# The second matmul of the edge network, issued in turn on the two halves of the rows

## The diff under test

`fc2` now handles a whole group in one call, placed where its first half was. It goes through the columns of the two `hid` halves in turn, so that four matmuls run on rows 0 to 63, 64 to 127, 0 to 63, 64 to 127; `w_ps[0]` receives the tiles of the first half of the rows, `w_ps[1]` those of the second. The host puts the edges' nodes and vectors in the matching order: two tiles of each half make a group.

```diff
-            def fc2(g, u, m, b):
+            def fc2(g, u, b):
 
                 if not valid(g, GROUPS):
                     return
                 par, h = u // 2, u % 2
-                if m == 0:
-                    if h == 0:
-                        pe.wait_ge(hid_ready, b + 1)
-                    if isinstance(g, int) and g == 0:
-                        pe.wait_ge(rows_ready, NT)
+                if h == 0:
+                    pe.wait_ge(hid_ready, b + 1)
+                if isinstance(g, int) and g == 0:
+                    pe.wait_ge(rows_ready, NT)
                 if valid(g - 1, GROUPS):
-                    pe.wait_ge(prod_ready, 2 * g + m - 1)
+                    pe.wait_ge(prod_ready, 2 * g)
                 for q in range(2):
-                    cols = slice((2 * m + q) * P, (2 * m + q + 1) * P)
-                    ins = nc.tensor.matmul(w_ps[m][:, q * NFC2:(q + 1) * NFC2], hid[FE * h:FE * h + FE, par, cols],
-                                           w[FE * h:FE * h + FE, W_FC2:W_FC2 + NFC2], start=(q == 0), stop=(q == 1),
-                                           skip_group_check=True)
-                ins.then_inc(fc2_done, 1)
+                    cols = slice((2 * h + q) * P, (2 * h + q + 1) * P)
+                    for m in range(2):
+                        half = slice(FE * m, FE * m + FE)
+                        ins = nc.tensor.matmul(w_ps[m][:, q * NFC2:(q + 1) * NFC2], hid[half, par, cols],
+                                               w[half, W_FC2:W_FC2 + NFC2], start=(q == 0), stop=(q == 1),
+                                               skip_group_check=True)
+                        if q == 1:
+                            ins.then_inc(fc2_done, 1)
...
                 turn(g - 1, u1, 0)
-                fc2(g, u, 0, 2 * i + u // 2)
+                fc2(g, u, 2 * i + u // 2)
                 outputs(g - 2, u2, 0)
                 turn(g - 1, u1, 1)
-                fc2(g, u, 1, 2 * i + u // 2)
                 merge(g - 3, u3, 0)
...
-        tiles = padded(a, TILES * P, 1 if a.ndim == 2 else 0).reshape(2, BLOCKS, J, P, -1)
-        return np.ascontiguousarray(tiles.transpose(1, 0, 2, 3, 4)).reshape(TILES, P, -1)
+        tiles = padded(a, TILES * P, 1 if a.ndim == 2 else 0).reshape(2, BLOCKS, 2, J // 2, P, -1)
+        return np.ascontiguousarray(tiles.transpose(1, 2, 0, 3, 4, 5)).reshape(TILES, P, -1)
```

## What the kernel has to compute

```python
h = jnp.maximum(_layernorm(x, axis=-1), 0.0)
s = h[:, :64] @ W_nl0
v = jnp.einsum('nmi,mk->nki', h[:, 64:].reshape(N, 32, 3), W_nl1)
w = jax.nn.relu(edge_feature @ W_fc1) @ W_fc2      # (E, 64) @ (64, 64) @ (64, 224)
w0, w1, w2, w3, w4 = jnp.split(w, [64, 128, 160, 192], axis=-1)
xs, xv = s[dst], v[dst]
# products of w0..w4 with xs, xv and the unit edge vectors, joined into tp
agg = jax.ops.segment_sum(tp, src, num_segments=N) / 32.0
# agg goes through W_out_s and W_out_v, then the gates; the result is added to x
```

## Where the time went without the edit

| | before |
|---|---|
| time, median of 3 runs | 1570.3 us (1552.1 to 1572.97) |
| the profiled execution | 1561.56 us, its span 1559.6 us |
| mean granted TensorE clock | 0.732 of full speed |
| PE busy | 1190.8 us (76%) |
| POOL busy | 1080.0 us (69%) |
| DVE busy | 903.2 us (58%) |
| ACT busy | 437.2 us (28%) |

### One profiled run, no edit

The page is one execution under the profiler, slowest core; times in us unless marked ns, Lnnn a source line. Parts: engine busy times, 40 slices in busy tenths (PEclk is TensorE's granted clock), DMA queues, the critical chain, the costliest instruction groups (busy, mean ns, idle before and its releaser), DMA issues.

```text
span 1559.6 us, 22874 instructions
## 1 busy us (share of the span) xinstructions
PE 1190.8 (76%) x5666; PEld 959.2 (62%) x5666; DVE 903.2 (58%) x3687; ACT 437.2 (28%) x843; POOL 1080.0 (69%) x842
## 2 busy tenths in 40 slices
PE   8368797776889878889588688797877878688910
PEld 5257675665767756667477566576756667577810
DVE  7428565646556556566465654665755556656805
ACT  5114223223222222233222322322322233222510
POOL 1653777777776777776777777777787776777780
PEclk9659677777766766767766877777977778767965
DMA  7511534445444345344453454544554344454557
GB/s 270 177 52 47 96 73 73 90 76 91 75 71 87 74 69 90 73 71 89 75 93 73 74 89 74 90 73 73 92 98 74 74 70 87 92 78 73 83 53 249
DMA packets 125500, 139.51 MB, mean 89 GB/s; under 512 B 37232, under 2 KB 101104, under 8 KB 125424
## 3 DMA queue, kind: packets, MB, share of 16 engines
q0 software_dynamic: 79872, 75.03, 33.5%
q1 hardware_dynamic: 45552, 63.80, 13.3%
HBM read 86.10 MB, written 52.66 MB: 89 GB/s over the span
## 4 chain that ended last, share of the span: by engine, by line
PE 56%; another core or an unknown queue 19%; issue 8%; DMA 8%; DVE 5%; ACT 3%; POOL 2%; ACTq 0%; SPq 0%; DVEq 0%; POOLq 0%
PE o_ps L454 19%; PE w_ps L423 13%; PE d_ps L469 10%; PE t_ps L438 10%; DMA sums<-to_add,add_idx 3%; DMA sums<-spare,add_idx 2%; ACT pT L552 1%; PE hid_ps L406 1%; POOL spare L328 1%; DVE products_space L727 1%; DMA to_idx<-nodes_to 1%; POOL sums L347 1%; ACT hid L544 0%; DVE products_space L698 0%
## 5 line engine op out<-in xcount | busy, mean ns | idle before, releaser
L454 PE MATMUL o_ps<-w,pT 128*128 128x96 f32 (+1 forms) x2496 | 434.0, 333 | 53.3 <-issue 52.7
L454 PEld LDWEIGHTS o_ps<-w,pT 128*128 128x128 f32 (+1 forms) x2496 | 407.4, 245 | 99.5 <-issue 93.3
L347 POOL DMA_INDIRECT sums<-to_add,add_idx x208 | 331.3, 1593 | 73.1 <-issue 36.4
L347 POOL DMA_INDIRECT sums<-spare,add_idx x208 | 330.8, 1590 | 73.1 <-DMA sums<-spare,add_idx 34.8
L423 PE MATMUL w_ps<-w,hid 64*128 64x224 f32 x832 | 279.0, 468 | 90.5 <-ACT hid L544 67.6
L328 POOL DMA_INDIRECT rows<-node_table,to_idx x208 | 207.1, 996 | 156.4 <-issue 66.3
L469 PE MATMUL d_ps<-msg,same 128*128 128x192 f32 x832 | 238.4, 421 | 85.5 <-ACT to_add L573 35.5
L328 POOL DMA_INDIRECT spare<-node_table,to_idx x208 | 204.5, 983 | 134.3 <-issue 57.0
L561 ACT ACTIVATE msg<-o_ps 128x448 f32<-128x448 f32 x208 | 113.2, 544 | 631.5 <-PE o_ps L454 340.7
L438 PE MATMUL t_ps<-w,products_space 128*128 128x128 f32 (+1 forms) x1248 | 248.6, 330 | 54.0 <-issue 38.8
L469 PEld LDWEIGHTS d_ps<-msg,same 128*128 128x128 f32 x832 | 173.3, 242 | 173.4 <-issue 143.3
(11 more groups left out here) (87 smaller groups left out, 806.8 us busy)
## 6 DMA issues: line engine op xcount, KB each, us to landing
from_row<-nodes_row SPq DMA_DIRECT2D x52, 512.0 KB
ef<-edge_t SPq DMA_DIRECT2D x52, 256.0 KB
spare<-sums SPq DMA_DIRECT2D x9, 480.0 KB, 5.1
sums<-zeros SPq DMA_DIRECT2D x6, 672.0 KB
rows<-node_table,to_idx POOLq DMA_INDIRECT x208
spare<-node_table,to_idx POOLq DMA_INDIRECT x208
sums<-to_add,add_idx POOLq DMA_INDIRECT x208
sums<-spare,add_idx POOLq DMA_INDIRECT x208
```

Source lines behind the costliest of these rows:

```text
L347: pool.indirect_dma_start(sums[t], bass.IndirectOffsetOnAxis(ap=add_idx[:, 2 * v + h, j:j + 1], axis=0), to_add[2 * v + h][:, j, :], None, ...
L454: ins = nc.tensor.matmul(o_ps[m][:, base + oc:base + oc + n], pT[c][u % 2][:, cols], w[0:ROWS[c], wc:wc + n], start=(q == 0 and c == 0), s ...
```

## Expected

The prediction took TensorE to bound the kernel, with GpSimd's work leaving a floor near 1452 us. Half of the 105 us taken from TensorE was counted: 1570 - 52 = 1518 us, with a range from 1460 to 1572 us.

## Timing with the edit

Faster: a run takes 7.1% less time than it did.

The changed kernel takes 1468.72 us as the median of 10 runs (1446.15 to 1524.13), the kernel before 1567.04 us as the median of 10 (1552.1 to 1581.1). The ratio is 0.9288, with a 95% interval of 0.9226 to 0.935. That ratio is taken over undisturbed executions alone, which for the change lie between 1446.15 and 1461.38 us, because more than half of its executions were over 1.5% longer than its shortest. The experiments ran on three chips, and each has the kernel before beside it on its own chip.

The account below looks back on a forecast made before the run.

Parts of the forecast that it names:

- TensorE bounds the loop before: Steady loop: TensorE is the busiest engine, 242 to 250 of 300 us, with 56% of the run's chain of waits.
- The two halves can run at once: Edge network's second matmul: neighbours on rows 0 to 63 and 64 to 127 were assumed to overlap; its records take 279.0 us.
- Five steps in place of eight, 105 us: Edge network's second matmul: a group's eight records take five steps if each matmul's two stay in order, saving 105 of 279.0 us.
- perfect pairing: Edge network's second matmul: the best case of overlap between the two halves of the rows, taking 139 us from TensorE.
- I count half of the 105 us: Whole kernel: only half of TensorE's 105 us saving reaches the end, 52 us, because GpSimd's order has waits of its own.
- The floor near 1452 us: GpSimd: 1330 us of work and issues, plus 42 us ahead of these matmuls and some 80 us behind, leave 1452 us.
- A lower clock for a less busy TensorE: TensorE: when less busy, it may be granted a lower clock than its 0.68 to 0.75; no time was given.
- VectorE gets its weights in time: VectorE, after the edge network's second matmul: no new wait appears and the second half's weights come earlier; no size given.
- The slower way, that nothing pairs and the first half's weights come later: Second edge-network matmul: no overlap, weights late by 97 us, a third showing, 1602 us; over 2% slower had chance 0.10.

## Looking back

### Why the prediction's mechanism held and its size was half of what came

The main cause: TensorE runs matmuls on rows 0 to 63 and on rows 64 to 127 at the same time. The second matmul of the edge network is busy for 144.2 us in place of 279.0 us, the loop on it got 131.2 us shorter, and the kernel went from 1567.04 to 1468.72 us. With all four matmuls of a group in one place but on one half of the rows, no two records started together and the ratio to the kernel before was 1.0023 (0.9975 to 1.0071); so neither the place nor VectorE's earlier second half brings time without the pairs. The new order of tiles was not tried without them.

The prediction took 105 us from TensorE, let half of it reach the end, and so forecast 52 us less; 98 us came by the medians.

- **TensorE bounds the loop before: right, with a limit.** Taking a different 832 records (a third of the output matmuls) away from the kernel before gave a ratio of 0.9294 (0.92 to 0.9388), close to the change's 0.9288. But busy time alone is not the measure: with four unpaired matmuls in one place TensorE was busy for 1116.2 us in place of 1190.8 us, and the kernel was no faster. Why is open.
- **The two halves can run at once: right, though it was an assumption.** No row of the kernel before showed it. Eight records now take 1.03 us where four took 1.02 us. The Trainium skill, TensorEngine Tiling (Array Packing), Key Properties, says that different tiles load and multiply in parallel; the traces agree, with 416 of the 832 records starting within 0.06 us of the one before, and none in the kernel before.
- **Five steps in place of eight, 105 us: too small.** That let the two records of each float32 matmul hold up the next matmul on the other half. They don't: the eight records take four steps of two, and the line lost 134.8 us, close to the 139 us that the prediction gave for perfect pairing. Even with the kernel's order at top, top, bottom, bottom the line was busy for only 147.0 us.
- **"I count half of the 105 us": the step that failed.** Much more than half arrived. Pairing took 134.8 us from the line, half of which would have been 67 us; the kernel got 98 us shorter by the medians (73%), and 106 to 121 us if the five shortest executions of the change (1446.15 to 1461.38 us) are set against 1567.04 us. The kernel fell until GpSimd's own work bounded it. In the changed kernel it is busy for 242 to 243 us of 300 us, and its issues, 0.30 us each, fill the other 56 to 57 us. A further third off the output matmuls left the shortest execution at 1438.52 us, and with one gather of four left out the kernel fell to 1323.97 us. The prediction halved the saving on top of this floor because GpSimd also waited for other things. Those waits were not GpSimd's own: in 900 us of the kernel before its gathers waited 57.3 us for indices and 29.0 us for products, and with the pairs 0.3 us for both. The loads of the indices stood behind a wait of SyncE for VectorE, 785.9 us before and 312.2 us after. With four unpaired matmuls in one place all of these stayed (68.3, 18.5 and 819.4 us). That VectorE was late because of TensorE fits this, but no run shows it by itself.
- **The floor near 1452 us: the right mechanism, but the number by luck.** It added to GpSimd's 1330 us the 42 us ahead of the first of these matmuls and some 80 us behind the last (the trace has 88.2 us). Of those, GpSimd is still issuing its last scatter-adds for some 53 us, which its 1330 us hold already; with the 35 us that follow them the sum is some 1407 us. Left out were some 38 us in which GpSimd waits, most of it before its first scatter-add. The two errors nearly cancel: in an execution of the change that took 1448.9 us GpSimd began its first gather at 44.5 us and ended its last scatter-add at 1411.8 us.
- **A lower clock for a less busy TensorE: did not happen.** The mean granted clock was 0.732 in the profiled execution before and 0.778 in that of the change. Over twelve executions of the change it was 0.737 to 0.778, over 31 of the kernel before 0.721 to 0.761.
- **VectorE gets its weights in time: right.** In 900 us of an execution of 1448.9 us the profile puts 0.7 us of its waits down to them. With the same pairs split over the two old places it was 124.3 us, and the kernel gained 2.0% where the change gained 5.4%. In that kernel the line was also busy longer, 178.5 us in place of 146.9 us, so what the late weights alone cost is not shown.
- **The slower way, that nothing pairs and the first half's weights come later: did not happen.** Four matmuls on one half in one place came nearest to it, and cost nothing either.

### What to carry to other kernels

Here matmuls that contract 64 rows ran in pairs when they were laid out so that neighbours use different halves of the rows and write different PSUM banks, and their time fell by 48%. Keep the pairs together: with each bank's pairs split between two calls the gain was smaller. To size such a gain, add up the full work of the next engine, with its issue gaps and with what lies ahead of it and behind it counted once; the time can't fall below that floor. The freed time is no more than an upper bound: the pairs brought the kernel nearly to the floor, but 74.6 us of TensorE's busy time that went by placing four unpaired matmuls together brought nothing. Of the next engine's waits, ask what releases them; here those for indices and products vanished with the pairs and belonged to no floor.

### What was not expected of the hardware

The order in which the kernel writes the four matmuls does not matter for pairing. With two on the top rows followed by two on the bottom rows, eight records took 1.03 us, as with the turns, and two were in flight from the first step. Where all four matmuls used one half, no two records started within 0.06 us of each other, so in that first step a bottom matmul runs beside the first top one and ahead of the second. The Trainium skill, TensorE: Matmul & The Clock Gate, Part 3: Packing small matmuls — row/col tiling, says that matmuls start and end in program order; here the measurement differs from the order in the kernel's source. Whether the engine or an earlier step of the build changes the order, the trace doesn't show.

TensorE's other lines got shorter too, at the same number of records: the output matmuls went from 434.0 to 371.7 us, the sums over equal nodes from 238.4 to 214.0 us, the transposes from 248.6 to 230.5 us. Their mean records shrank (333 to 301 ns for the first), and the mean granted clock was higher (0.732 and 0.778). With the four matmuls in one place and nothing paired the output matmuls took 415.6 us at 0.738, so part of this comes without pairing; why the clock is granted as it is was not tried.
